# A factorized pair-interaction tower on one core: 31 full blocks in twos in place of 32, with another table of gathers

## The chip, the cores and the metric

The kernel runs on one core of a Trainium2 chip, in float32. The metric is the device time of one execution in microseconds, as the median of several runs; lower is better. The engines are named as the profile names them: PE (matrix multiply), PEld (its weight loads), DVE (elementwise), ACT (activations), POOL (issues the gathers), SP (issues the plain transfers).

## What is computed

For each of 1024 samples, 32 embedding rows of 64 numbers are gathered from 32 tables. Each of the 496 pairs of fields has its own 64x64 matrix, and the pair's value is a bilinear form. The 496 values and 16 dense ones go through an MLP of 512, 256 and 1.

```python
e = jnp.stack([tbl_f[ids[:, f]] for f in range(32)], axis=1)      # (1024, 32, 64)
p, q = e[:, ROW_IDX], e[:, COL_IDX]                               # ROW_IDX < COL_IDX, 496 pairs
z = jnp.einsum('bne,hne,bnh->bn', p, kernel, q)                   # kernel (64, 496, 64)
h = jnp.concatenate([z, dense_ctx], axis=1)                       # (1024, 512)
h = jnp.maximum(h @ W_top1 + b_top1, 0.0)
h = jnp.maximum(h @ W_top2 + b_top2, 0.0)
y = h @ W_top3
```

## The kernel before

The batch is cut into 8 tiles of 128 samples. POOL gathers the 32 fields of a tile into `emb`, one indirect transfer for each field. PE turns fields to `emb_t`, two at a time (the "turns", line 491, copied out of PSUM by DVE at line 408), so that the embedding dimension lies on the partitions: "pair" m is fields 2m and 2m+1, one on the upper 64 partitions and one on the lower 64. A matmul on one half of the partitions and one on the other run side by side.

The 496 pair matrices stay in SBUF (`k_sb`) and are worked off in 32 blocks, each of 16 places: two halves (fields 2m and 2m+1) of 8 slots (the lower fields i). There are two kinds:

- S ("straight") blocks, line 517: the stationary operand is the turned embedding, the pair matrices stream, 512 columns a half. The product with field i (DVE, line 434) goes to one of 5 `prod_s` buffers. Its sums over 64 numbers are made by ACT, one instruction pair for a slot (line 342, 12 of 16 slots), and by DVE for the last four (line 444).
- T ("turned") blocks, line 510: the pair matrices are stationary, and 128 samples stream, 8 times a half. DVE multiplies (line 421) into one of 11 `prod_t` buffers, and PE sums over the partitions with a 0/1 matrix: the "picks", line 532, four blocks at a time.

Each block and each turn takes one of three PSUM slots (`u_ps`). PE may fill a slot when DVE has emptied the one used three before (`slot_free`). DVE multiplies in the order of the blocks, and sums the S block n-1 after it has multiplied block n.

Which lower fields a pair has sets the shape: for m = 0 to 3, 4 to 7 and so on, the last group of 8 fields is cut off by the condition i < j. Before, these cut-off pieces are put together in 8 "ragged" S blocks of two pieces (widths 3 and 5, or 1 and 7), each with 14 real places and 2 filled with zero matrices. So 16 of 512 places are padding.

In between, PE works on the MLP of the tile before. Behind block 5: the last four picks of the tile before, `spread_straight` (line 558) and turn 1. Behind 9 and 13: the two halves of layer 1 (line 566), and turn 2. Behind 18: layer 2 (line 575). Behind 23 (`SUMS_AT`): the logits (line 585) and the first four picks. Behind 27 (`LATE_SUMS_AT`): the next four, and the first turn of the next tile (`EARLY_TURN_AT`). Behind 31 (`SPREAD_AT`): the next four. ACT copies what the MLP leaves in PSUM, in its own program order between the sums of S blocks: `copy_acc` (347), `copy_spread` (351), `hidden1` (356), `hidden2` (362), `copy_logit` (370). PE's `late_sums` first waits for `y_copied`, which `copy_logit` raises, since picks write over the logits' place.

The gathers are paced by a table: field f of the next tile waits until PE has filled block `GATHER_AT[f]` (the last fields: `OWN_GATHER_AT`, blocks of their own tile), and PE waits at block n+5 (`OWED`) until the gathers due at block n are issued (line 304). In tile 0 the table `FIRST_GATHERS` holds some gathers back until DVE has emptied a given slot, and the turns are finer (`FIRST_PARTS`, `FIRST_TURN_AT`).

```python
    order = ["SS", "TSSTSS", "TSTTSTSTSS", "TSTTSTSTSTSTTT"]
```

Of the kernel before, what the change touches and what calls it, by code (L numbers as in the profile page):

```python
# [41 lines left out]


def plan_blocks():

# [1 line left out]
    blocks = []
    for a in range(GROUPS):
        x, y = ragged(a)
        fulls = [full(GROUP_PAIRS * a + d, c) for d in range(GROUP_PAIRS) for c in range(a)]  # L50
        group = [*fulls[:2 * a], x, *fulls[2 * a:], y]
        if a == GROUPS - 1:

            group = [*fulls[:2 * a], x, *fulls[2 * a:3 * a], y, *fulls[3 * a:]]
        blocks += zip(group, [kind == "T" for kind in order[a]], strict=True)
    assert all(len(b) == 1 and b[0][2] == SLOTS for b, turned in blocks if turned)
    return blocks
# [53 lines left out]
def places(n):  # L111

    out = []
    for half in range(HALVES):
        for m, i0, w, at in BLOCKS[n]:
            out += [(half * SLOTS + at + d, i0 + d, 2 * m + half) for d in range(w) if i0 + d < 2 * m + half]
    return out
# [582 lines left out]
```

How the kernel before makes its waits and increments, by code:

```python
        @block.gpsimd  # L284
        def _(pool):
            pool.wait_ge(first_ids_loaded, 16)
            for t in range(TILES):
                if t == 1:
                    pool.wait_ge(ids_loaded, 16)
                for f in range(FIELDS):
                    parts = PARTS if t else FIRST_PARTS
                    part = next(p for p, (_, stop) in enumerate(parts) if f < 2 * stop)
                    arrived = gathered[t % EMBS][part] if t else first_gathered[part]
                    if t > 0:
                        pool.wait_ge(slot_filled, used(*divmod(gather_at(t, f), NB)))
                    elif f in FIRST_GATHERS:
                        pool.wait_ge(slot_emptied, SLOT_USE[FIRST_GATHERS[f]] + 1)
                    nc.gpsimd.indirect_dma_start(
                        emb[t % EMBS][:, f * EMBED:(f + 1) * EMBED], None, tables[f],
                        bass.IndirectOffsetOnAxis(ap=ids_sb[:, t, f:f + 1], axis=0),
                    ).then_inc(arrived, 16)
                    if t > 0:
                        pool.nop().then_inc(issued, 1)
# [1 line left out]
        @block.sync  # L306
# [8 lines left out]
                    if c == 1 or (c > 1 and c == K_WITH_PART[p - 1]):  # L315
                        first, last = FIRST_PARTS[p]
                        sp.wait_ge(first_gathered[p], 16 * 2 * (last - first))
                    cols = slice(c * K_PER_LOAD * BANK, (c + 1) * K_PER_LOAD * BANK)
# [34 lines left out]
            def hidden1(t):  # L353
                act.wait_ge(mlp_mm, 3 * t + 2)
                for m in range(4):
```

## Time and profile before

| what | before |
|---|---|
| median of 3 runs (lowest, highest) | 408.71 us (408.46, 410.31) |
| the profiled execution: its own time | 408.42 us |
| its span, first to last instruction | 406.6 us |
| PE busy | 377.2 us, 93% |
| DVE busy | 360.1 us, 89% |
| ACT busy | 317.1 us, 78% |
| POOL busy | 242.0 us, 60% |
| granted clock, mean | 0.996 |

The profiled execution lies 1.8 us above its span, and 0.3 us below the median. Busy shares are unions of the instructions' spans. A matmul's end is modelled and overlaps the next one, so the step from one start to the next says what it costs.

### The profile page before, as it was taken

To read this page: it belongs to the slowest core of one execution; us is meant where nothing else is said; L and a number is where in the kernel's file an instruction comes from. 1 tells how busy PE (TensorE), PEld (TensorE's weight loads), DVE (VectorE), ACT (ScalarE), POOL (GpSimd) and SP (SyncE) were. 2 spreads that over 40 slices of the span, in tenths; PEclk is the share of its full clock that TensorE was granted. 3 is DMA by queue.
4 is the path that set the end of the run, shared out by engine and by line. 5 is a ranking of instruction groups with operands and counts; after the bars stand their busy time and mean duration, and the time that the engine had idled before them with its cause. 6 is when DMAs were issued, how large, how long until landed. Compare 5 with 4: busy or idle time off the path is not lost.

```text
span 406.6 us, 13543 instructions
## 1 busy us (share of the span) xinstructions
PE 377.2 (93%) x4528; PEld 274.8 (68%) x4528; DVE 360.1 (89%) x479; ACT 317.1 (78%) x2887; POOL 242.0 (60%) x260
## 2 busy tenths in 40 slices
PE   0468889999999999999999999999999999999997
PEld 0245567587766877687675877677776877678766
DVE  0267999999999999999999999999999999999981
ACT  1167776899859997699859997699959998599972
POOL 5777777777765776467745777457745777500000
PEclk9998999999999999999999999999999999999999
DMA  3576771111110111001100111001100111000000
GB/s 87 180 233 193 256 217 28 28 27 28 28 24 23 28 28 28 18 22 30 29 18 22 27 31 26 21 21 27 30 21 19 29 31 29 16 10 2 2 3 0
DMA packets 14565, 19.53 MB, mean 48 GB/s; under 512 B 7192, under 2 KB 7840, under 8 KB 14496
## 3 DMA queue, kind: packets, MB, share of 16 engines
q0 software_dynamic: 8192, 8.40, 9.1%
q1 hardware_dynamic: 6304, 10.27, 7.9%
q8 instruction: 36, 0.59, 0.6%
q14 instruction: 33, 0.27, 0.2%
HBM read 18.65 MB, written 0.00 MB: 46 GB/s over the span
## 4 chain that ended last, share of the span: by engine, by line
PE 85%; DVE 7%; DMA 3%; POOL 3%; issue 3%; ACT 0%; POOLq 0%
PE u_ps L510 28%; PE u_ps L517 27%; PE side_ps L532 14%; PE side_ps L566 7%; DVE prod_t L421 4%; PE side_ps L575 3%; PE u_ps L491 3%; POOL emb L299 3%; DVE prod_s L434 2%; DMA emb<-tbl,ids_sb 2%; PE u_ps L593 1%; PE side_ps L585 1%; PE side_ps L558 1%; DVE h L444 1%; PE u_ps L607 0%
## 5 line engine op out<-in xcount | busy, mean ns | idle before, releaser
L342 ACT ACTIVATE prod_s<-prod_s 128x64 f32<-128x64 f32 x1408 | 297.5, 403 | 79.1 <-DVE prod_s L434 78.3
L299 POOL DMA_INDIRECT emb<-tbl,ids_sb x256 | 241.8, 945 | 114.8 <-issue 54.8
L342 ACT ACTIVATION_READ_ACCUMULATOR prod_s<-prod_s 128x1 f32 x1408 | 279.8, 317 | 0.0
L434 DVE TENSOR_TENSOR prod_s<-u_ps,emb 128x640 f32<-128x640 f32 (+4 forms) x192 | 157.3, 859 | 15.3 <-PE u_ps L517 15.3
L421 DVE TENSOR_TENSOR prod_t<-u_ps,emb_t 128x1024 f32<-128x1024 f32 x128 | 154.7, 1214 | 6.3 <-PE u_ps L510 6.3
L510 PEld LDWEIGHTS u_ps<-emb_t,k_sb 64*128 64x128 f32 x2048 | 130.0, 189 | 44.8 <-issue 22.8
L517 PE MATMUL u_ps<-k_sb,emb_t 64*128 64x512 f32 (+4 forms) x768 | 140.1, 481 | 2.8 <-DVE emb_t L408 1.6
L510 PE MATMUL u_ps<-emb_t,k_sb 64*128 64x128 f32 x2048 | 137.3, 277 | 5.5 <-DVE prod_t L421 2.5
L517 PEld LDWEIGHTS u_ps<-k_sb,emb_t 64*128 64x128 f32 x768 | 60.5, 192 | 25.9 <-issue 14.9
L532 PE MATMUL side_ps<-prod_t,pick_sb 128*32 128x256 f32 x1024 | 63.3, 382 | 0.0
L444 DVE TENSOR_REDUCE h<-prod_s 128x4 f32<-128x256 f32 x128 | 52.1, 407 | 0.0
L532 PEld LDWEIGHTS side_ps<-prod_t,pick_sb 128*32 128x32 f32 x1024 | 32.0, 109 | 18.6 <-DVE prod_t L421 0.2
L408 DVE COPY emb_t<-u_ps 128x512 f32<-128x512 f32 (+2 forms) x28 | 21.3, 762 | 16.6 <-PE u_ps L491 15.7
L491 PE MATMUL u_ps<-id_sb,emb 64*128 64x64 f32 x256 | 14.3, 237 | 18.8 <-DMA emb<-tbl,ids_sb 18.6
L566 PEld LDWEIGHTS side_ps<-h_t,w_sb 128*128 128x128 f32 x224 | 26.1, 191 | 6.2 <-ACT h_t L351 5.3
L491 PEld LDWEIGHTS u_ps<-id_sb,emb 64*128 64x128 f32 x256 | 10.5, 142 | 27.8 <-issue 18.1
L566 PE MATMUL side_ps<-h_t,w_sb 128*128 128x128 f32 x224 | 28.7, 281 | 0.0
L575 PE MATMUL side_ps<-h_t,w_sb 128*128 128x128 f32 x112 | 14.4, 281 | 0.0
L575 PEld LDWEIGHTS side_ps<-h_t,w_sb 128*128 128x128 f32 x112 | 13.0, 191 | 0.8
L356 ACT ACTIVATE h_t<-side_ps,b_sb 128x128 f32<-128x128 f32 x28 | 8.5, 447 | 0.0
L351 ACT ACTIVATE h_t<-side_ps 128x512 f32<-128x512 f32 x7 | 6.7, 961 | 0.0
L362 ACT ACTIVATE h_t<-side_ps,b_sb 128x128 f32<-128x128 f32 x14 | 5.5, 536 | 0.0
(23 smaller groups left out, 33.5 us busy)
## 6 DMA issues: line engine op xcount, KB each, us to landing
k_sb<-k_pairs SPq DMA_DIRECT2D x16, 512.0 KB, 4.6
emb<-tbl,ids_sb POOLq DMA_INDIRECT x256, 2.4
w_sb<-w SPq DMA_DIRECT2D x1, 1024.0 KB
w_sb<-w SPq DMA_DIRECT2D x1, 512.0 KB
h<-dense SPq DMA_DIRECT2D x8, 8.0 KB
out<-y_row SPq DMA_DIRECT2D x8, 0.5 KB
ids_sb<-ids SPq DMA_DIRECT2D x1, 112.0 KB, 2.4
id_sb<-ident SPq DMA_DIRECT2D x1, 64.0 KB, 2.3
```

Of the source, the lines that this page charges most:

```text
L299: nc.gpsimd.indirect_dma_start(emb[t % EMBS][:, f * EMBED:(f + 1) * EMBED], None, tables[f], bass.IndirectOffsetOnAxis(ap=ids_sb[:, t, f:f ...
L342: done = nc.scalar.activation(slot, slot, ACT.Copy, accum_out=acc_ps[:, t % 2, column:column + 1])
L408: nc.vector.tensor_copy(emb_t[t % 2][:, first:last, :].rearrange("p m (h b) -> p m h b", h=HALVES), turned_half[:, :last - first]).then_in ...
L421: done = nc.vector.tensor_tensor(prod_t[at % TRING][:].rearrange("p (h x) -> p h x", h=HALVES), u, low.unsqueeze(1).to_broadcast([P, HALVE ...
L434: done = nc.vector.tensor_tensor(product[:, :, cols], u[:, :, cols], low.unsqueeze(1).to_broadcast([P, HALVES, w * EMBED]), ALU.mult)
L444: nc.vector.tensor_reduce(h0[t][:, column:column + ON_DVE], product[:, cols].rearrange("p (n e) -> p n e", e=EMBED), AX_X, ALU.add,).then_ ...
L491: done = nc.tensor.transpose(u[:, at:at + P // 2], emb[t % EMBS][rows, 2 * m * EMBED:(2 * m + 2) * EMBED], id_sb[rows, rows])
L510: done = nc.tensor.matmul(u[:, half * BANK + d * P:half * BANK + (d + 1) * P], k_sb[rows, n * BANK + d * P:n * BANK + (d + 1) * P], emb_t[ ...
L517: done = nc.tensor.matmul(u[:, half * BANK + s * EMBED:half * BANK + (s + w) * EMBED], emb_t[t % 2][rows, m], k_sb[rows, n * BANK + s * EM ...
L532: done = nc.tensor.matmul(side_ps[quad:quad + QUAD, :T_CHUNKS].rearrange("p c b -> p (c b)"), pick_sb[:, 30 - 2 * place:62 - 2 * place], p ...
L566: done = nc.tensor.matmul(side_ps[:, m], w1_sb[:, c, m * P:(m + 1) * P], h0_t[:, c], start=(c == 0), stop=(c == 3))
L575: done = nc.tensor.matmul(side_ps[:, m], w2_sb[:, c, m * P:(m + 1) * P], h1_t[:, c], start=(c == 0), stop=(c == 3))
```

## The change

It does these things:

- The plan has 31 blocks, all of whose 16 places are real. The pairs (2m, 2m+1), which lie within one "pair" m, are taken out of the ragged blocks and make one block of their own, `DIAGONAL`: 16 matmuls of 64 columns, each with its own stationary operand. The others of the cut-off pieces make 6 blocks of two pieces (widths 2 and 6, or 4 and 4). So there are 15 S blocks (8 full, 6 of two pieces, the diagonal) and 16 T blocks, before 16 and 16.
- The kinds come in twos: STTSTTS STTSSTTSS STTSSTTSSTTSSTT.
- ACT sums 12 slots of each S block (before 12 of a full one and 10 of a ragged one): 180 a tile, before 176.
- `prod_t` has 13 buffers (before 11), `emb` 2 (before 3).
- `GATHER_AT`, `OWN_GATHER_AT`, `FIRST_GATHERS` and `FIRST_TURN_AT` are new. The early turn and `late_sums` stand behind block 26 (before 27), the third picks behind 30 (before 31).

```diff
+def ragged(*pieces):
+
+    block, at = [], 0
+    for m in pieces:
+        first = m // GROUP_PAIRS * GROUP
+        block.append((m, first, 2 * m - first, at))
+        at += 2 * m - first
+    assert at == SLOTS
+    return block
...
+DIAGONAL = [(2 * s + half, s, half) for half in range(HALVES) for s in range(SLOTS)]
...
-    order = ["SS", "TSSTSS", "TSTTSTSTSS", "TSTTSTSTSTSTTT"]
...
+    blocks = [
+        ragged(1, 3), *fulls(4), *fulls(5), ragged(2, 6), *fulls(6), *fulls(7), ragged(5, 7),
+        *fulls(8), *fulls(9), *fulls(10), *fulls(11), ragged(9, 11),
+        *fulls(12), *fulls(13), *fulls(14)[:1], ragged(10, 14), *fulls(14)[1:],
+        *fulls(15)[:1], ragged(13, 15), DIAGONAL, *fulls(15)[1:]]
+    order = "STTSTTS" "STTSSTTSS" "STTSSTTSSTTSSTT"
...
-TRING = 11
-EMBS = 3
...
-GATHER_AT = [6, 6, 7, 8, 8, 9, 9, 10, 11, 11, 12, 14, 14, 15, 16, 16, 17, 18, 18, 19, 20, 20, 21, 24, 25, 28, 29]
-OWN_GATHER_AT = [0, 1, 1, 2, 3]
-FIRST_GATHERS = {16: ("turn", 0, 1), 18: ("u", 0, 2), 20: ("turn", 0, 2), 23: ("u", 0, 4), 24: ("u", 0, 5),
-                 27: ("turn", 0, 3), 29: ("u", 0, 6), 31: ("u", 0, 7)}
+TRING = 13
+EMBS = 2
...
+GATHER_AT = [6, 7, 8, 9, 9, 10, 11, 12, 13, 13, 14, 15, 16, 17, 18, 18, 19, 20, 21, 22, 24, 25, 27, 28, 29]
+OWN_GATHER_AT = [0, 1, 2, 3, 4, 6, 7]
 FIRST_GATHERS = {16: ("turn", 0, 1), 18: ("u", 0, 2), 20: ("turn", 0, 2), 23: ("u", 0, 4), 24: ("u", 0, 5),
-                 27: ("turn", 0, 3), 29: ("u", 0, 6), 31: ("u", 0, 7)}
+                 27: ("u", 0, 6), 29: ("turn", 0, 3), 31: ("u", 0, 7)}
...
-FIRST_TURN_AT = {0: 0, 2: 1, 4: 2, 6: 3, 10: 4, 16: 5, 21: 6}
-EARLY_TURN_AT = 27
+FIRST_TURN_AT = {0: 0, 1: 1, 3: 2, 7: 3, 11: 4, 16: 5, 21: 6}
+EARLY_TURN_AT = 26
...
-LATE_SPREAD_AT, HIDDEN1_AT, LATE_HIDDEN1_AT, HIDDEN2_AT, SUMS_AT, LATE_SUMS_AT, SPREAD_AT = 5, 9, 13, 18, 23, 27, 31
-LAST_SPREAD_AT = 29
+LATE_SPREAD_AT, HIDDEN1_AT, LATE_HIDDEN1_AT, HIDDEN2_AT, SUMS_AT, LATE_SUMS_AT, SPREAD_AT = 5, 9, 13, 18, 23, 26, 30
+LAST_SPREAD_AT = 28
...
+                    if BLOCKS[n] is DIAGONAL:
+
+                        by_four = emb[t % EMBS][:].rearrange("p (s f e) -> p f s e", f=4, e=EMBED)
+                        done = nc.vector.tensor_tensor(
+                            product.rearrange("p h (s e) -> p h s e", e=EMBED),
+                            u.rearrange("p h (s e) -> p h s e", e=EMBED), by_four[:, 1:3], ALU.mult)
...
+                if BLOCKS[n] is DIAGONAL:
+                    for m, s, half in sorted(DIAGONAL):
+                        rows = slice(half * EMBED, (half + 1) * EMBED)
+                        done = nc.tensor.matmul(
+                            u[:, half * BANK + s * EMBED:half * BANK + (s + 1) * EMBED], emb_t[t % 2][rows, m],
+                            k_sb[rows, n * BANK + s * EMBED:n * BANK + (s + 1) * EMBED], start=True, stop=True)
+                    done.then_inc(slot_filled, 1)
+                    return
```

On ACT, between two tiles' logits copies, the order before is as follows (`x34` counts slots; L347 is `copy_acc`, L351 the spread's copy, L356 and L362 layers 1 and 2, L370 the logits' copy).

```order
L342 ACTIVATE prod_s,acc_ps<-prod_s 128x64 x42
L347 ACTIVATE h_1<-acc_ps 128x176
L342 ACTIVATE prod_s,acc_ps<-prod_s 128x64 x32
L351 ACTIVATE h_t<-side_ps 128x512
L342 ACTIVATE prod_s,acc_ps<-prod_s 128x64 x44
L356 ACTIVATE h_t<-side_ps,b_sb 128x128 x4
L342 ACTIVATE prod_s,acc_ps<-prod_s 128x64 x34
L362 ACTIVATE h_t<-side_ps,b_sb 128x128 x2
L342 ACTIVATE prod_s,acc_ps<-prod_s 128x64 x24
L370 ACTIVATE y_row<-side_ps 1x128
```

The same piece of ACT in the changed kernel (lines are 9 higher):

```order
L351 ACTIVATE prod_s,acc_ps<-prod_s 128x64 x48
L356 ACTIVATE h_1<-acc_ps 128x180
L351 ACTIVATE prod_s,acc_ps<-prod_s 128x64 x12
L360 ACTIVATE h_t<-side_ps 128x512
L351 ACTIVATE prod_s,acc_ps<-prod_s 128x64 x48
L365 ACTIVATE h_t<-side_ps,b_sb 128x128 x4
L351 ACTIVATE prod_s,acc_ps<-prod_s 128x64 x36
L371 ACTIVATE h_t<-side_ps,b_sb 128x128 x2
L351 ACTIVATE prod_s,acc_ps<-prod_s 128x64 x36
L379 ACTIVATE y_row<-side_ps 1x128
```

Between layer 1's copy and the logits' copy there are now 72 slots, before 58, because block 23, behind which the logits stand, is now an S block itself; between the copies of the spread and of layer 1 there are 48, before 44, and ahead of the spread's 12 instead of 32.

On PE, at the end of a tile, from the early turn (L491) to the picks behind the last block (L532), before:

```order
L491 MATMUL u_ps<-id_sb,emb 128x64 x16
L517 MATMUL u_ps<-k_sb,emb_t 128x64 x2
L517 MATMUL u_ps<-k_sb,emb_t 128x448 x2
L510 MATMUL u_ps<-emb_t,k_sb 128x128 x24
L532 MATMUL side_ps<-prod_t,pick_sb 32x256 x16
```

The same place in the changed kernel (L508 is the turn, L542 a straight block, L525 the diagonal, L535 a turned block, L557 the picks):

```order
L508 MATMUL u_ps<-id_sb,emb 128x64 x16
L542 MATMUL u_ps<-k_sb,emb_t 128x128 x2
L542 MATMUL u_ps<-k_sb,emb_t 128x384 x2
L525 MATMUL u_ps<-k_sb,emb_t 128x64 x16
L535 MATMUL u_ps<-emb_t,k_sb 128x128 x16
L557 MATMUL side_ps<-prod_t,pick_sb 32x256 x16
```

The stretch has four blocks in both, but one turned block has given way to the diagonal, whose 16 matmuls are written singly (a float32 matmul shows in the profile as two instructions).

On DVE, at the start of tile 1, before (blocks 0, 1 and 2, with the sums of block 0 and 1):

```order
L434 TENSOR_TENSOR prod_s<-u_ps,emb 128x2x192
L434 TENSOR_TENSOR prod_s<-u_ps,emb 128x2x320
L434 TENSOR_TENSOR prod_s<-u_ps,emb 128x2x64
L434 TENSOR_TENSOR prod_s<-u_ps,emb 128x2x448
L444 TENSOR_REDUCE h_1<-prod_s 128x4
L421 TENSOR_TENSOR prod_t<-u_ps,emb_t 128x1024
```

and in the changed kernel:

```order
L451 TENSOR_TENSOR prod_s<-u_ps,emb 128x2x128
L451 TENSOR_TENSOR prod_s<-u_ps,emb 128x2x384
L430 TENSOR_TENSOR prod_t<-u_ps,emb_t 128x1024
L461 TENSOR_REDUCE h_1<-prod_s 128x4
L430 TENSOR_TENSOR prod_t<-u_ps,emb_t 128x1024
```

Block 1 is now a turned one; one sum still stands between the products of blocks 1 and 2.

## Rows read from the trace of the kernel before

**Rows 1.** Busy time by engine, one tile: stretch, length, PE, PEld, DVE, ACT, POOL, clock, DMA
```profile
250.07:296.61 46.54, 46.10 (x570) 33.88 (x567) 44.77 (x60) 39.41 (x363) 30.20 (x32) 1.00 0.11 25
```

**Rows 2.** Timeline of PE, one tile: start, length, engine, line, what [idle before]
```profile
250.07 0.71 PE L491 MATMUL u_ps<-id_sb,emb 64*128 64x64 f32 x16
250.62 1.20 PE L517 MATMUL u_ps<-k_sb,emb_t 64*128 64x64 f32 x8
251.65 3.23 PE L510 MATMUL u_ps<-emb_t,k_sb 64*128 64x128 f32 x48
254.81 1.93 PE L532 MATMUL side_ps<-prod_t,pick_sb 128*32 128x256 f32 x32
256.67 2.11 PE L517 MATMUL u_ps<-k_sb,emb_t 64*128 64x192 f32 x16
...
261.94 1.16 PE L510 MATMUL u_ps<-emb_t,k_sb 64*128 64x128 f32 x16 [0.32 <-DVE prod_t L421]
...
265.57 2.05 PE L517 MATMUL u_ps<-k_sb,emb_t 64*128 64x512 f32 x12
...
271.28 2.06 PE L510 MATMUL u_ps<-emb_t,k_sb 64*128 64x128 f32 x32
...
294.74 1.94 PE L532 MATMUL side_ps<-prod_t,pick_sb 128*32 128x256 f32 x32
296.61 0.71 PE L491 MATMUL u_ps<-id_sb,emb 64*128 64x64 f32 x16
```

**Rows 3.** Timeline of DVE: start of a tile, and block 14
```profile
257.86 2.48 DVE L434 TENSOR_TENSOR prod_s<-u_ps,emb 128x384 f32<-128x384 f32 x4 [0.56 <-PE u_ps L517]
260.26 0.41 DVE L444 TENSOR_REDUCE h<-prod_s 128x4 f32<-128x256 f32 x1
260.58 1.21 DVE L421 TENSOR_TENSOR prod_t<-u_ps,emb_t 128x1024 f32<-128x1024 f32 x1
...
278.45 1.21 DVE L434 TENSOR_TENSOR prod_s<-u_ps,emb 128x1024 f32<-128x1024 f32 x1
279.58 1.21 DVE L421 TENSOR_TENSOR prod_t<-u_ps,emb_t 128x1024 f32<-128x1024 f32 x1
```

**Rows 4.** Timeline of PE: blocks 14 and 15, 19 to 23, and the logits
```profile
277.31 1.08 PE L517 MATMUL u_ps<-k_sb,emb_t 64*128 64x512 f32 x4
278.22 1.05 PE L510 MATMUL u_ps<-emb_t,k_sb 64*128 64x128 f32 x16
...
284.97 1.95 PE L510 MATMUL u_ps<-emb_t,k_sb 64*128 64x128 f32 x32
286.76 1.03 PE L517 MATMUL u_ps<-k_sb,emb_t 64*128 64x512 f32 x4
287.69 1.16 PE L510 MATMUL u_ps<-emb_t,k_sb 64*128 64x128 f32 x16
288.78 0.49 PE L585 MATMUL side_ps<-h_t,w_sb 128*1 128x128 f32 x3
```

**Rows 5.** Timeline of ACT: layer 1's copy to the logits' copy, first instructions only
```profile
278.39 1.21 ACT L356 ACTIVATE h_t<-side_ps,b_sb 128x128 f32<-128x128 f32 x4
279.69 0.26 ACT L342 ACTIVATE prod_s<-prod_s 128x64 f32<-128x64 f32 x1
...
284.67 0.34 ACT L342 ACTIVATE prod_s<-prod_s 128x64 f32<-128x64 f32 x1
...
286.64 0.79 ACT L362 ACTIVATE h_t<-side_ps,b_sb 128x128 f32<-128x128 f32 x2
287.14 0.43 ACT L342 ACTIVATE prod_s<-prod_s 128x64 f32<-128x64 f32 x1
...
292.54 0.29 ACT L370 ACTIVATE y_row<-side_ps 1x128 f32<-1x128 f32 x1
```

**Rows 6.** Tile 0: POOL's gather 18, and PE's turn 4 (timelines)
```profile
25.35 0.94 POOL L299 DMA_INDIRECT emb<-tbl,ids_sb  x1 [0.30 <-DVE prod_t L421]
...
37.38 0.34 PE L491 MATMUL u_ps<-id_sb,emb 64*128 64x64 f32 x4 [0.41 <-DMA emb<-tbl,ids_sb]
```

More of the change, by code:

```diff
@@ L35, in full, with fulls @@
     return [(m, SLOTS * c, SLOTS, 0)]
-def ragged(a):
-    m, i = GROUP_PAIRS * a, SLOTS * a
-    return [(m + 1, i, 3, 0), (m + 2, i, 5, 3)], [(m, i, 1, 0), (m + 3, i, 7, 1)]
-def plan_blocks():
-    order = ["SS", "TSSTSS", "TSTTSTSTSS", "TSTTSTSTSTSTTT"]
[L47 to L57, printed above, removed]
+def ragged(*pieces):
[7 more added lines that the diff above has]
+DIAGONAL = [(2 * s + half, s, half) for half in range(HALVES) for s in range(SLOTS)]
+def plan_blocks():
+    def fulls(m):
+        return [full(m, c) for c in range(m // GROUP_PAIRS)]
+    blocks = [
[4 more added lines that the diff above has]
+    order = "STTSTTS" "STTSSTTSS" "STTSSTTSSTTSSTT"
+    plan = list(zip(blocks, [kind == "T" for kind in order], strict=True))
+    assert all(len(b) == 1 and b[0][2] == SLOTS for b, turned in plan if turned)
+    return plan
 PLAN = plan_blocks()
@@ L74, in part_of @@
 def part_of(parts, n):
-    return next(p for p, (_, stop) in enumerate(parts) if max(m for m, _, _, _ in BLOCKS[n]) < stop)
+    return next(p for p, (_, stop) in enumerate(parts) if max(piece[0] for piece in BLOCKS[n]) < stop)
 LOW = SLOTS // 2
@@ L111, in places @@
 def places(n):
[L113 to L117, printed above, removed]
+    if BLOCKS[n] is DIAGONAL:
+        return [(half * SLOTS + s, 2 * m, 2 * m + 1) for m, s, half in DIAGONAL]
+    return [(half * SLOTS + at + d, i0 + d, 2 * m + half)
+            for half in range(HALVES) for m, i0, w, at in BLOCKS[n] for d in range(w)]
 def act_slots(n):
@@ L251, in build @@
         gathered = [[sem(f"gathered{b}_{p}") for p in range(len(PARTS))] for b in range(EMBS)]
-        k_loaded = [sem(f"k_loaded{c}") for c in range(NB // K_PER_LOAD)]
+        k_loaded = [sem(f"k_loaded{c}") for c in range(K_WITH_PART[-1])]
         issued = sem("issued")
@@ L661, in k_by_block @@
 def k_by_block(k):
-    order = np.full((HALVES, NB, SLOTS), PAIRS)
+    blocks = np.empty((HALVES, EMBED, NB, SLOTS, EMBED), k.dtype)
     for n in range(NB):
         for s, i, j in places(n):
-            order[s // SLOTS, n, s % SLOTS] = pair_row(i, j)
-    padded = np.concatenate([k, np.zeros((EMBED, 1, EMBED), k.dtype)], axis=1)
-    return np.concatenate([padded[:, order[half].reshape(-1)].reshape(EMBED, -1) for half in range(HALVES)])
+            pair = k[:, pair_row(i, j)]
+            swapped = BLOCKS[n] is DIAGONAL and s < SLOTS
+            blocks[s // SLOTS, :, n, s % SLOTS] = pair.T if swapped else pair
+    return blocks.reshape(HALVES * EMBED, NB * BANK)
 def kernel(**inputs):
```

5 lines of the change are left out of this document (4 added, 1 removed).

## The prediction

> **What bounds the kernel now.** I read the busy time of one whole tile first, between two early turns. The tiles after the first repeat each other, so one is enough. In it PE is busy 46.10 of 46.54 us, DVE 44.77, ACT 39.41 and POOL 30.20 [rows 1]. A tile's time is thus PE's, but DVE has only 1.8 us to spare: one block less must be found on both. That the two are close also means that the share does not say who waits; the timeline does. Cut at PE's own marks, the tile falls into stretches [rows 2]: blocks 28 to 31 with their picks, 250.62 to 256.67, 6.05 us (A); blocks 0 to 5 with picks, spread and turn, to 265.57, 8.90 us (B); blocks 6 to 9 with half of layer 1, to 271.28, 5.71 us (C); blocks 10 to 27, to the start of the late picks, 294.74, 23.46 us (D); those picks and the early turn, 1.87 + 0.55 us (E). The sum is 46.54. Inside B the reader sees the one place where PE plainly waits: block 5 for DVE, 0.32 us idle at 261.94. There four of six blocks are S, and DVE needs 1.13 us for a product (278.45 to 279.58) and 0.32 for a sum (260.26 to 260.58) where PE needs 0.89 to 0.93 for a block [rows 3, 4]. ACT looks free, but it works in bursts: a slot costs 0.197 us (ten from 284.67 to 286.64), and its sums of blocks 14 to 22 fill nearly all the time between layer 1's copy at 278.39 and the logits' copy at 292.54 [rows 5]. PE needs that copy at 294.74: 1.9 us later.
>
> **The change, stretch by stretch.** Prices on PE from start to start: a turned block 0.89 (two from 284.97 to 286.76), one ahead of PE's own work 1.09 (287.69 to 288.78), a straight one 0.91 to 0.93 (277.31 to 278.22, 286.76 to 287.69) [rows 4]. For a block of two pieces I take 0.95: its columns are those of a full one, with one more pair of loads.
>
> A, now blocks 27 to 30: two pieces, the diagonal, two turned, picks. The diagonal's 16 float32 matmuls are 32 instructions of 64 columns, each with its own load of 128 columns. No row shows such a run. From below: 16 transposes of the same width, each with a load, start within 0.55 us [rows 2], so 32 take 1.10. From above: the block at 250.62 takes 1.03 us; its 448 columns are worth 448/512 of a straight block's 0.91, 0.80, which leaves 0.23 for four 64-column instructions, or 1.84 for 32. I take 1.6, nearer to the second, since its row is of the very same kind of matmul, while a transpose makes do with one pass. A becomes 0.95 + 1.6 + 0.89 + 1.09 + 1.86 = 6.39, **0.34 more**.
>
> Here a rule of the Trainium skill speaks against the change. The page "TensorE: Matmul & The Clock Gate", section "LDWEIGHTS (loading the stationary operand)", has a load cost its columns over 1.2 GHz, however few rows it has: an estimate of 107 ns for 128 columns, so 3.4 us for 32 loads one behind the other, and about 422 us in all. In this trace 16 such loads pass in 0.55 us, 34 ns each, so I do not follow it, and keep it among the rivals.
>
> B: block 5 waits for the slot of block 2, so DVE sets it: from the end of block 0's matmuls 0.23 to DVE's start (278.22 to 278.45), the two pieces 1.20 (half of 257.86 to 260.26), block 1 1.13, block 0's sum 0.32, block 2 1.13 and its last 0.08, then 0.15 until PE starts (DVE's product ends at 261.79, PE starts at 261.94): 4.24 [rows 2 to 4]. PE's four blocks would take 3.62. With block 0 before (0.95) and block 5 to the end of the turn behind it (261.94 to 265.57, 3.63) B is 8.82, **0.08 less**: one sum fewer stands ahead of PE, but two products still do.
>
> C has three straight blocks and a turned one before, two and two after: **no change**.
>
> D is where the removed block should pay. PE alone: two turned blocks go, one straight comes, 23.46 - 1.79 + 0.93 = 22.60. But ACT now has 72 slots between layer 1's copy and the logits' copy, before 58, and PE is back for that copy one block sooner. Count from block 10's start: its matmuls 0.93, 0.23 to DVE, 1.21 its product, 0.03 to ACT; then, with no idle, eight sums of twelve slots (10, 11, 14, 15, 16, 19, 20, 23) at 2.36; layer 1's copy 1.0 and layer 2's 0.50 (two instructions from 286.64 to 287.14, so four take 1.0), the logits' 0.29, and 0.15 back to PE: 23.22 [rows 3 to 5]. PE waits 0.6 us at `late_sums`, and D is 23.22, **0.24 less**. DVE has 17 products, 9 sums and a copy there, some 22.9 us, so it is no bound. What is behind the waiting picks on PE is the early turn and the whole next tile; nothing of it can start.
>
> E is the same. A tile changes by 0.34 - 0.08 - 0.24 = **+0.02 us**, seven of them by 0.1.
>
> Tile 0 has no MLP, and DVE bounds it: a block less is at most a product and a sum, 1.45 us. Against that, gather 18, which starts as a product of DVE ends (25.35), waits for block 2, now the second turned block instead of the first, 1.13 us later; all gathers behind it come later too, and turn 4 already waits for its own at 37.38 [rows 6]. Between 1.45 and 0.3 less; I take 0.9. The end of the last tile pays A once more, 0.34.
>
> At nothing I cost: DVE's strided operand in the diagonal (as many elements as a full block); two more `prod_t` and one fewer `emb` (no product waits for a pick now, and gathers start only at block 6, when the tile before last has long been read); the smaller load of pair matrices; and the table of gathers in full tiles. Its cover is POOL's idle time: a gather every 1.25 us (0.94 and 0.30) is 40 us of 46.5 [rows 1, 6]. Without that cover each missing microsecond of POOL would be one of the tile.
>
> Sum: 408.42 + 0.1 - 0.9 + 0.3 = **408.0 us** by the profiled execution's own time, which is 0.3 below the median. A measurement of this kernel tells about 0.5% (2 us) from no change; this is less.
>
> **Rivals.** *ACT is in time.* If sums or copies go a little faster, or PE and DVE take longer in D, the wait at `late_sums` vanishes, and D is PE's 22.60: 0.6 less a tile, seven times, 403.7 us. For it: the wait is 0.6 of a 23 us chain, 3%. Against: ACT's pitch of 0.197 us a slot is very regular, and the chain was counted without any gap. With the diagonal at 1.10 as well it is 399.7.
>
> *The diagonal is dear* (the other side). If its loads are not hidden behind 64-column matmuls, the diagonal stands on PE in every tile, eight times. A turned block passes a pair of loads in 0.11 us (0.89 / 8): 16 pairs at that pace are 1.8, 409.6 us, still no change; 32 loads one by one at it are 3.5, 423 us. From 1.94 on it decides for slower. The row of transposes speaks against it; that those stream a single pass each leaves it open. The rule cited above belongs here.
>
> *The twos do nothing, and the gathers less.* The runs of two could end DVE's wait in B altogether (0.6 a tile, about 404), or a late gather could hold a turn; I see no row for either.
>
> **How the numbers follow.** My forecast, with ACT late and the diagonal between 1.1 and 1.84: 0.50, of it 0.14 faster, 0.33 the same, 0.03 slower (faster needs a diagonal below 1.43, or more from tile 0). ACT in time: 0.27, of it 0.23 faster and 0.04 the same. The dear diagonal: 0.13, all slower. Anything else: 0.10, of it 0.04 faster, 0.03 the same, 0.03 slower. Together 0.41 faster, 0.40 the same, 0.19 slower. The range goes from ACT in time with a diagonal of 1.25, 401, to a diagonal of 2.1, between its upper bound and the loads one by one, 412. For the forecast alone it is 404 to 410.
>
> **What would show it.** The tile's period between early turns, forecast 46.6. The start-to-start time of the diagonal: 1.6. ACT without idle from block 10's sum to the logits' copy, and PE idle about 0.6 us ahead of the picks behind block 26, released by that copy: if PE does not idle there, the first rival holds. PE's idle at block 5, about 0.6. Tile 0's late picks about 0.9 us earlier. It would be wrong if the diagonal were under 1.4 or over 1.9, or if the picks did not wait.

## The result, and the profile after

The changed kernel takes 419.2 us (median; 418.8 to 419.7) against 408.7 of the kernel before: a ratio of 1.025, 95% interval 1.024 to 1.027. The profiled execution took 418.82 us, with a span of 417.0 (before 406.6). So it is slower by 2.5%, where 408.0 was forecast.

The view of busy time by stretch, over one tile of the changed kernel, cut at the same marks as before (A, B, C, D, and E with the early turn; columns as in [rows 1]):

```profile
257.54:264.00 6.46, 6.46 (x111) 5.15 (x107) 6.01 (x8) 3.80 (x40) 2.83 (x3) 1.00 0.09 18
264.00:272.83 8.83, 8.54 (x127) 6.52 (x124) 8.20 (x11) 6.59 (x63) 4.71 (x5) 1.00 0.09 21
272.83:278.65 5.82, 5.82 (x66) 4.67 (x63) 5.38 (x9) 3.91 (x36) 3.54 (x4) 1.00 0.09 18
278.65:302.53 23.88, 22.67 (x250) 17.02 (x249) 22.73 (x30) 23.12 (x221) 18.09 (x20) 1.00 0.13 28
302.53:304.94 2.41, 2.41 (x49) 1.48 (x50) 1.19 (x2) 2.41 (x24) 1.05 (x2) 1.00 0.15 33
```

PE fills A, C and E, and lacks 0.29 us in B and 1.21 in D. The tile takes 47.40 us, 0.86 more than before [rows 1]. Set beside the forecast:

| stretch | before | forecast | changed |
|---|---|---|---|
| A, blocks 27 to 30 and picks | 6.05 | 6.39 | 6.46 |
| B, blocks 0 to 5, picks, spread, turn | 8.90 | 8.82 | 8.83 |
| C, blocks 6 to 9, half of layer 1 | 5.71 | 5.71 | 5.82 |
| D, block 10 to the late picks | 23.46 | 23.22 | 23.88 |
| E, late picks and early turn | 2.42 | 2.42 | 2.41 |
| late picks of tile 0 (place in the span) | 61.89 | 61.0 | 65.53 |
| late picks of the last tile to the end of the span | 18.8 | 19.1 | 19.7 |

Seven periods of +0.84 on average (5.9 us; the first of them was 46.72 us long before), tile 0 (+3.6) and the last tile (+0.9) make the 10.4 us of span.

The timeline of PE in the changed kernel, at turn 4 of tile 0 and around the diagonal, block 5 and the late picks of a full tile; it answers to [rows 2] and [rows 6] (L508 turns, L542 straight blocks, L525 the diagonal, L535 turned blocks, L557 picks):

```profile
37.80 0.34 PE L508 MATMUL u_ps<-id_sb,emb 64*128 64x64 f32 x4 [0.23 <-DVE prod_t L430]
40.67 2.08 PE L542 MATMUL u_ps<-k_sb,emb_t 64*128 64x512 f32 x4 [2.54 <-DVE emb_t L417]
42.51 3.66 PE L535 MATMUL u_ps<-emb_t,k_sb 64*128 64x128 f32 x32
...
257.54 1.09 PE L542 MATMUL u_ps<-k_sb,emb_t 64*128 64x128 f32 x8
258.47 1.89 PE L525 MATMUL u_ps<-k_sb,emb_t 64*128 64x64 f32 x32
260.20 0.55 PE L535 MATMUL u_ps<-emb_t,k_sb 64*128 64x128 f32 x6
...
264.97 1.95 PE L535 MATMUL u_ps<-emb_t,k_sb 64*128 64x128 f32 x32
...
269.20 1.16 PE L535 MATMUL u_ps<-emb_t,k_sb 64*128 64x128 f32 x16 [0.29 <-DVE prod_t L430]
...
302.53 1.93 PE L557 MATMUL side_ps<-prod_t,pick_sb 128*32 128x256 f32 x32 [1.21 <-ACT y_row L379]
```

The diagonal takes 1.73 us from start to start (258.47 to 260.20). The late picks wait 1.21 us for ACT's copy of the logits, in each of seven tiles. In tile 0 a turn is followed by 2.54 us in which PE waits for DVE's copy of it.

The timeline of ACT in the same tile, from layer 1's copy (L365) over layer 2's (L371) to the logits' (L379), which answers to [rows 5]:

```profile
285.83 1.33 ACT L365 ACTIVATE h_t<-side_ps,b_sb 128x128 f32<-128x128 f32 x4
287.02 0.28 ACT L351 ACTIVATE prod_s<-prod_s 128x64 f32<-128x64 f32 x1
...
294.13 0.94 ACT L371 ACTIVATE h_t<-side_ps,b_sb 128x128 f32<-128x128 f32 x2
294.63 0.58 ACT L351 ACTIVATE prod_s<-prod_s 128x64 f32<-128x64 f32 x1
...
300.16 0.80 ACT L351 ACTIVATE prod_s<-prod_s 128x64 f32<-128x64 f32 x1
...
301.59 0.80 ACT L351 ACTIVATE prod_s<-prod_s 128x64 f32<-128x64 f32 x1
...
301.80 0.66 ACT L379 ACTIVATE y_row<-side_ps 1x128 f32<-1x128 f32 x1
```

The starts keep a pitch of 0.2 us a slot, but the length of one instruction grows from 0.28 to 0.80 us while ACT runs without a break; the logits' copy takes 0.66 us, before 0.29. So the ends are further apart than the starts: from 295.21 (294.63 + 0.58) to 302.39 (301.59 + 0.80) there are 35 slots, 0.205 us each.

Tile 0 on DVE: the copy of turn 4 (L417) and the next product in the changed kernel,

```profile
40.16 0.41 DVE L417 COPY emb_t<-u_ps 128x256 f32<-128x256 f32 x1
42.79 1.22 DVE L451 TENSOR_TENSOR prod_s<-u_ps,emb 128x1024 f32<-128x1024 f32 x1 [2.22 <-PE u_ps L542]
```

and in the kernel before, where the copy of the same turn has a product behind it that does not need it:

```profile
39.17 0.41 DVE L408 COPY emb_t<-u_ps 128x256 f32<-128x256 f32 x1
39.50 1.21 DVE L421 TENSOR_TENSOR prod_t<-u_ps,emb_t 128x1024 f32<-128x1024 f32 x1
```

In the changed kernel PE, then DVE, then PE again wait for each other through a turn that stands right ahead of the block that needs it (turns 3, 4 and 5, ahead of 7, 11 and 16; before, turns 3 to 6 stood two or three blocks ahead).

### The profile page after: what moved, and what is told of

Its sections match the earlier page's. It is cut to its first block, busy times and chain, and to the rows that moved or that the text cites. A ratio compares the mean times of both kernels' runs of the same rounds, so it can differ in the third digit from the quotient of the medians.

```text
span 417.0 us, 13814 instructions
## 1 busy us (share of the span) xinstructions
PE 375.0 (90%) x4656; PEld 283.1 (68%) x4656; DVE 349.9 (84%) x447; ACT 320.7 (77%) x2951; POOL 242.0 (58%) x260
## 4 chain that ended last, share of the span: by engine, by line
PE 43%; ACT 36%; DVE 12%; issue 5%; POOL 3%; DMA 1%; DVEq 0%
ACT prod_s L351 33%; PE side_ps L557 11%; PE u_ps L542 11%; PE u_ps L535 11%; DVE prod_s L451 6%; DVE prod_t L430 4%; PE side_ps L591 3%; PE u_ps L525 3%; POOL emb L308 3%; PE u_ps L508 2%; ACT h_t L365 2%; DVE h L461 1%; DMA emb<-tbl,ids_sb 1%; PE u_ps L618 1%; ACT h_t L371 1%
## 5 line engine op out<-in xcount | busy, mean ns | idle before, releaser
L351 ACT ACTIVATE prod_s<-prod_s 128x64 f32<-128x64 f32 x1440 | 301.2, 427 | 87.8 <-DVE prod_s L451 87.8
L351 ACT ACTIVATION_READ_ACCUMULATOR prod_s<-prod_s 128x1 f32 x1440 | 288.9, 341 | 0.0
L451 DVE TENSOR_TENSOR prod_s<-u_ps,emb 128x1024 f32<-128x1024 f32 (+3 forms) x160 | 137.0, 897 | 25.5 <-PE u_ps L542 24.8
L535 PEld LDWEIGHTS u_ps<-emb_t,k_sb 64*128 64x128 f32 x2048 | 128.9, 192 | 29.8 <-issue 15.1
L535 PE MATMUL u_ps<-emb_t,k_sb 64*128 64x128 f32 x2048 | 134.0, 279 | 4.0 <-DVE prod_t L430 2.1
L542 PE MATMUL u_ps<-k_sb,emb_t 64*128 64x512 f32 (+3 forms) x640 | 118.4, 488 | 8.2 <-DVE emb_t L417 7.9
L542 PEld LDWEIGHTS u_ps<-k_sb,emb_t 64*128 64x128 f32 x640 | 51.7, 190 | 34.5 <-issue 23.8
L557 PE MATMUL side_ps<-prod_t,pick_sb 128*32 128x256 f32 x1024 | 63.3, 382 | 8.6 <-ACT y_row L379 8.5
L557 PEld LDWEIGHTS side_ps<-prod_t,pick_sb 128*32 128x32 f32 x1024 | 32.0, 109 | 27.9 <-ACT y_row L379 9.8
L461 DVE TENSOR_REDUCE h<-prod_s 128x4 f32<-128x256 f32 x120 | 49.0, 408 | 0.0
L417 DVE COPY emb_t<-u_ps 128x512 f32<-128x512 f32 (+2 forms) x28 | 21.4, 763 | 27.2 <-PE u_ps L508 27.0
L508 PE MATMUL u_ps<-id_sb,emb 64*128 64x64 f32 x256 | 14.4, 238 | 19.0 <-DMA emb<-tbl,ids_sb 18.5
L508 PEld LDWEIGHTS u_ps<-id_sb,emb 64*128 64x128 f32 x256 | 10.7, 143 | 27.8 <-issue 19.3
L525 PEld LDWEIGHTS u_ps<-k_sb,emb_t 64*128 64x128 f32 x256 | 15.6, 188 | 2.1
L525 PE MATMUL u_ps<-k_sb,emb_t 64*128 64x64 f32 x256 | 15.2, 268 | 0.0
L443 DVE TENSOR_TENSOR prod_s<-u_ps,emb 128x1024 f32<-128x1024 f32 x8 | 9.8, 1225 | 2.2 <-PE u_ps L525 2.2
```

Source lines behind the costliest of these rows:

```text
L351: done = nc.scalar.activation(slot, slot, ACT.Copy, accum_out=acc_ps[:, t % 2, column:column + 1])
L451: done = nc.vector.tensor_tensor(product[:, :, cols], u[:, :, cols], low.unsqueeze(1).to_broadcast([P, HALVES, w * EMBED]), ALU.mult)
L461: nc.vector.tensor_reduce(h0[t][:, column:column + ON_DVE], product[:, cols].rearrange("p (n e) -> p n e", e=EMBED), AX_X, ALU.add,).then_ ...
L508: done = nc.tensor.transpose(u[:, at:at + P // 2], emb[t % EMBS][rows, 2 * m * EMBED:(2 * m + 2) * EMBED], id_sb[rows, rows])
L525: done = nc.tensor.matmul(u[:, half * BANK + s * EMBED:half * BANK + (s + 1) * EMBED], emb_t[t % 2][rows, m], k_sb[rows, n * BANK + s * EM ...
L535: done = nc.tensor.matmul(u[:, half * BANK + d * P:half * BANK + (d + 1) * P], k_sb[rows, n * BANK + d * P:n * BANK + (d + 1) * P], emb_t[ ...
```

## The experiments

The kernel before took 408.8 to 409.6 us beside these runs; ratios are against it, with their 95% intervals.

| run | us | ratio | tile, us |
|---|---|---|---|
| logits_first | 409.45 | 1.0021 (1.0004 to 1.0038) | 46.12 |
| diagonal_in_two | 413.74 | 1.0129 (1.0099 to 1.016) | 46.67 |
| turns_ahead | 417.31 | 1.0217 (1.0189 to 1.0245) | 47.38 |
| gather_18 | 419.43 | 1.024 (1.0211 to 1.027) | 47.38 |
| holds_dropped | 418.88 | 1.0222 (1.0203 to 1.0241) | 47.39 |
| gathers_before | 419.14 | 1.0231 (1.0216 to 1.0246) | 47.39 |
| five_on_dve | 414.87 | 1.0121 (1.0102 to 1.0141) | 46.76 |
| late_picks_27 | 417.51 | 1.0214 (1.0198 to 1.0231) | 46.98 |
| logits_turns_holds | 406.62 | 0.9937 (0.9922 to 0.9952) | 46.12 |
| early_turn_28 | 406.02 | 0.9936 (0.9919 to 0.9954) | 46.36 |
| turn_28_first | 405.92 | 0.9919 (0.9904 to 0.9934) | 46.11 |

### The logits' copy ahead of one block's sums

```diff
                 for n in range(NB):
+                    if t > 0 and n == SUMS_AT:
+                        copy_logit(t - 1)
                     if not TURNED[n]:
                         sum_block(t, n)
...
-                    if t > 0 and n == SUMS_AT:
-                        copy_logit(t - 1)
```

> The changed kernel, only that ACT copies the logits of the tile before ahead of its sums of block 23 instead of behind them. Theory ACT (PE's wait of 1.21 us ahead of the late picks in each tile is ACT being late with that copy, because its sums of 14 to 23 stand ahead of it): the copy starts some 2.4 us earlier, the wait goes altogether, the stretch from block 10 to the late picks falls from 23.88 to about PE's own 22.7, the period between early turns from 47.40 to 46.2; seven times 1.2, 419.2 - 8.3 = 410.9 us. Rival DVE (DVE is the true bound behind it, with 17 products, 9 sums and a copy in that stretch, and PE would wait for slots instead): the wait moves to other blocks of the same stretch, the period stays above 47.0, the time above 416. Tile 0 unchanged, late picks at 65.5.

Measured: 409.45 us, the tile 46.12. Stretch D in the windows view, and the one wait that is left to PE in a tile:

```profile
273.15:295.74 22.59, 22.59 (x249) 17.01 (x249) 21.44 (x28) 21.83 (x209) 17.11 (x19) 1.00 0.14 28
```
```profile
PE u_ps L535 <- DVE prod_t L430: 0.3, 1, 0.3
```

D falls to 22.59 us, which is PE's own time in it, and nothing takes the place of the wait. The theory of ACT holds, and the theory of DVE falls: one line in ACT's order is worth 1.28 us a tile, 9.0 of the 9.3 us by which the span is shorter (417.0 to 407.7). The other 0.3 are tile 0, which the edit does not touch: its late picks stand at 65.17 in this execution, at 65.53 in that of the changed kernel.

### Less work on ACT, and other work ahead of the wait

```diff
-ON_DVE = 4
+ON_DVE = 5
```

> The changed kernel, only that DVE sums five slots of each straight block in place of four, ACT eleven in place of twelve. Theory ACT (its chain of sums sets the late picks): ACT's eight blocks in the stretch from block 10 take 1.6 us less and DVE's nine sums some 0.7 more, beside PE; PE's wait of 1.21 us goes, the period falls to 46.2 to 46.4, the time to 411 to 412 us. Rival DVE (DVE is the bound next to it): the period stays above 46.9, the time above 415.5.

Measured: 414.87 us, the tile 46.76; both theories missed the number. PE's waits in a tile:

```profile
PE side_ps L557 <- ACT y_row L379: 0.4, 1, 0.4
PE u_ps L535 <- DVE prod_t L430: 0.4, 1, 0.4
```

The timeline of ACT near the end of the chain:

```profile
297.34 0.26 ACT L351 ACTIVATE prod_s<-prod_s 128x64 f32<-128x64 f32 x1 [0.36 <-DVE prod_s L451]
...
299.52 0.29 ACT L379 ACTIVATE y_row<-side_ps 1x128 f32<-1x128 f32 x1
```

The wait falls from 1.21 to 0.42 us. With shorter sums ACT catches up with DVE and stands for its products: part of the chain is then DVE's. And 11 slots behind a break the logits' copy takes 0.29 us again.

```diff
-LATE_SPREAD_AT, HIDDEN1_AT, LATE_HIDDEN1_AT, HIDDEN2_AT, SUMS_AT, LATE_SUMS_AT, SPREAD_AT = 5, 9, 13, 18, 23, 26, 30
+LATE_SPREAD_AT, HIDDEN1_AT, LATE_HIDDEN1_AT, HIDDEN2_AT, SUMS_AT, LATE_SUMS_AT, SPREAD_AT = 5, 9, 13, 18, 23, 27, 30
```

> The changed kernel, only that the late picks stand behind block 27 instead of 26, so that the early turn (0.55 us) and block 27 (0.93) stand ahead of them; ACT's order is untouched. Theory ACT (PE waits 1.21 us for a copy that ends when ACT's sums are done, not for anything of PE's or DVE's): 1.48 us of PE's work covers the wait, the period falls to 46.2, the time to 411 us. Rival (a chain through DVE and the slots holds PE in that stretch anyway): PE's wait moves to block 27 or to the picks behind, the period stays above 47.0, the time above 416.

Measured: 417.51 us, the tile 46.98. The timeline of PE:

```profile
253.10 0.66 PE L508 MATMUL u_ps<-id_sb,emb 64*128 64x64 f32 x16
254.35 1.14 PE L542 MATMUL u_ps<-k_sb,emb_t 64*128 64x128 f32 x8 [0.60 <-DVE prod_t L430]
255.42 1.93 PE L557 MATMUL side_ps<-prod_t,pick_sb 128*32 128x256 f32 x32
```

The wait for ACT is gone, as the theory says, but only 0.42 us of its price come back: PE comes to block 27 earlier than DVE has emptied the slot, and waits there. Here the rival was nearer. So the picks behind block 26 do two things: they need ACT's copy in time, and they are the 1.9 us of PE in which DVE catches up. Of the runs here only the earlier copy gives back the whole wait.

### The price of the diagonal

```diff
-                    for m, s, half in sorted(DIAGONAL):
+                    for half in range(HALVES):
                         rows = slice(half * EMBED, (half + 1) * EMBED)
                         done = nc.tensor.matmul(
-                            u[:, half * BANK + s * EMBED:half * BANK + (s + 1) * EMBED], emb_t[t % 2][rows, m],
-                            k_sb[rows, n * BANK + s * EMBED:n * BANK + (s + 1) * EMBED], start=True, stop=True)
+                            u[:, half * BANK:(half + 1) * BANK], emb_t[t % 2][rows, 15],
+                            k_sb[rows, n * BANK:(n + 1) * BANK], start=True, stop=True)
```

> The changed kernel, but the diagonal's 16 matmuls of 64 columns are two of 512 columns with the embeddings of fields 30 and 31; the values of those 16 pairs are not those of the reference. Theory of a sum (the diagonal costs 1.73 us on PE in place of some 0.93, on the path that sets the end, eight times): the stretch from the early turn to the end of the picks falls from 6.46 to 5.65, the period from 47.40 to 46.6, the time by 6.4 to 412.8 us. Rival (PE gains nothing, since ACT's chain or DVE decide the period anyway): PE waits 0.8 us more ahead of the late picks or at block 5, the period stays at 47.4, the time falls by less than 2 us.

Measured: 413.74 us, the tile 46.67. The timeline of PE:

```profile
251.73 1.94 PE L557 MATMUL side_ps<-prod_t,pick_sb 128*32 128x256 f32 x32 [1.21 <-ACT y_row L379]
...
254.15 1.09 PE L542 MATMUL u_ps<-k_sb,emb_t 64*128 64x128 f32 x8
255.07 1.02 PE L525 MATMUL u_ps<-k_sb,emb_t 64*128 64x512 f32 x4
255.93 2.15 PE L535 MATMUL u_ps<-emb_t,k_sb 64*128 64x128 f32 x32
258.01 1.94 PE L557 MATMUL side_ps<-prod_t,pick_sb 128*32 128x256 f32 x32
```

The block falls from 1.73 to 0.86 us; the two turned blocks behind it take 2.08 instead of 1.93, and 0.73 us a tile remain. The sum's theory holds: what PE saves there comes through whole, although PE still waits 1.21 us for ACT later in the tile, because all of ACT's chain starts earlier too. The diagonal costs nearly as much as two straight blocks (1.73 us against twice 0.91), so taking out a block of padding saved PE only 0.2 us of its own work a tile: it is busy 45.9 us, the sum of the five stretches above, against 46.10 [rows 1].

### Tile 0: turns or gathers

```diff
-FIRST_TURN_AT = {0: 0, 1: 1, 3: 2, 7: 3, 11: 4, 16: 5, 21: 6}
+FIRST_TURN_AT = {0: 0, 1: 1, 3: 2, 7: 3, 10: 4, 14: 5, 20: 6}
```

> The changed kernel, only that in tile 0 turn 4 stands before block 10 instead of 11, turn 5 before 14 instead of 16, turn 6 before 20 instead of 21. Theory of turns (PE and DVE idle through a turn that stands right ahead of the first block that needs it; DVE 2.22 us at turn 4, 1.27 at turn 5): most of these waits go, the late picks of tile 0 come some 2.5 us earlier (63.0 in place of 65.5), the time is about 416.7 us. Theory of gathers (gather 18 left 1.69 us later, so the fields are late): PE waits for the gathers at the earlier places instead, the late picks come less than 1 us earlier, the time stays over 418.2. The period stays at 47.4 by both.

Measured: 417.31 us. The timeline of PE at the end of tile 0:

```profile
62.16 1.93 PE L557 MATMUL side_ps<-prod_t,pick_sb 128*32 128x256 f32 x32
65.66 0.71 PE L508 MATMUL u_ps<-id_sb,emb 64*128 64x64 f32 x16 [1.57 <-DMA emb<-tbl,ids_sb]
```

The late picks come 3.4 us earlier than in the changed kernel, more than expected, so the places of the turns are the main cause of tile 0's delay. Part of it may be the clock: it is at half speed from 40 to 46 us in the trace of the changed kernel, and from 53 to 55 here (see the last section). But 1.57 us are lost at the next turn, which waits for a gather of tile 1. The kernel before has the same wait at this place:

```profile
63.99 0.71 PE L491 MATMUL u_ps<-id_sb,emb 64*128 64x64 f32 x16 [0.16 <-DMA emb<-tbl,ids_sb]
```

So already before, POOL's gathers and not DVE set the end of tile 0, if only by 0.16 us. In the changed kernel gather 18 had lost time, and with it all that follow 1.25 us apart (timeline of POOL):

```profile
27.04 0.94 POOL L308 DMA_INDIRECT emb<-tbl,ids_sb  x1 [2.00 <-DVE prod_t L430]
```

Two runs let the gathers go earlier without touching the turns:

```diff
-FIRST_GATHERS = {16: ("turn", 0, 1), 18: ("u", 0, 2), 20: ("turn", 0, 2), 23: ("u", 0, 4), 24: ("u", 0, 5),
+FIRST_GATHERS = {16: ("turn", 0, 1), 18: ("u", 0, 1), 20: ("turn", 0, 2), 23: ("u", 0, 4), 24: ("u", 0, 5),
```

> The changed kernel, only that in tile 0 gather 18 waits for DVE's product of block 1 instead of block 2. By both theories gather 18 leaves at about 25.4 us instead of 27.04, and those behind it 1.7 earlier. Theory of gathers: all of tile 0 hangs on them, the late picks come some 1.7 us earlier (63.8), the time is 417.5. Theory of turns: only turn 3's wait for its fields (1.06 us at 32.01) can go, and part of that comes back at turn 4, which stands where it stood among DVE's products; the late picks come 0 to 1.1 us earlier, the time is 418.1 to 419.2. The period stays at 47.4 by both.

```diff
-FIRST_GATHERS = {16: ("turn", 0, 1), 18: ("u", 0, 2), 20: ("turn", 0, 2), 23: ("u", 0, 4), 24: ("u", 0, 5),
-                 27: ("u", 0, 6), 29: ("turn", 0, 3), 31: ("u", 0, 7)}
+FIRST_GATHERS = {16: ("turn", 0, 1), 20: ("turn", 0, 2), 29: ("turn", 0, 3)}
```

> The changed kernel, only that in tile 0 no gather is held back by a product of DVE (the run that moved gather 18 alone was not clear: there gather 23 was held too, and PE was late from the first turn on). All gathers leave 1.25 us apart, gather 18 at 25.4, gather 47 at 61.6. Theory of gathers: the late picks of tile 0 come 1.7 us earlier (63.8), the time is 417.5. Theory of turns: DVE's idle time at turns 4 and 5 (2.22 and 1.27 us) stays, the late picks come at 64.4 to 65.5, the time is over 418.1.

Measured: 419.43 and 418.88 us, no gain that can be told. In the profiled executions the late picks come at 67.66 and 66.92, later than either theory had them; both have long stretches at half clock in tile 0 (42 to 48 us, and 34 to 40 with 51 to 53), so their place does not decide. The waits do. In the second run gather 18 leaves early (timeline of POOL), and PE waits as long as in the changed kernel, 7.9 us in the first 70, for DVE's copies of turns (view of PE's waits; lines are one lower there):

```profile
25.44 0.95 POOL L307 DMA_INDIRECT emb<-tbl,ids_sb  x1 [0.30 <-issue]
```
```profile
PE u_ps L541 <- DVE emb_t L416: 7.9, 5, 2.6
```

The theory of turns holds for the changed kernel; with the turns ahead, the gathers are the next bound.

### The table of gathers in the full tiles

```diff
-TRING = 13
-EMBS = 2
+TRING = 11
+EMBS = 3
-GATHER_AT = [6, 7, 8, 9, 9, 10, 11, 12, 13, 13, 14, 15, 16, 17, 18, 18, 19, 20, 21, 22, 24, 25, 27, 28, 29]
+GATHER_AT = [6, 6, 7, 8, 8, 9, 9, 10, 11, 11, 12, 14, 14, 15, 16, 16, 17, 18, 18, 19, 20, 20, 21, 24, 25, 28, 29]
-OWN_GATHER_AT = [0, 1, 2, 3, 4, 6, 7]
+OWN_GATHER_AT = [0, 1, 1, 2, 3]
```

> The changed kernel with the gathers of the full tiles as before: the old table of 27 early and 5 own gathers, three buffers of embeddings, eleven of turned products. My forecast costed this part of the change at nothing, with POOL's idle time as its cover: period 47.4, time within 0.6 us of 419.2. Rival (the gathers hold PE in the changed kernel: its loads show 8.9 us of idle time put down to POOL): the period falls by 0.3 us or more, the time by 2 us or more.

Measured: 419.14 us, the tile 47.39. The new table, the buffer of embeddings that went and the two product buffers that came change nothing here, as costed; the idle time put down to POOL at PE's loads is no wait that counts.

### A version that beats both

The copy, the turns and the holds together (turn 3 ahead of block 6 as well):

```diff
-FIRST_TURN_AT = {0: 0, 1: 1, 3: 2, 7: 3, 11: 4, 16: 5, 21: 6}
+FIRST_TURN_AT = {0: 0, 1: 1, 3: 2, 6: 3, 10: 4, 14: 5, 20: 6}
```

> The changed kernel with the logits' copy ahead of block 23's sums, and in tile 0 turns 3, 4, 5 and 6 ahead of blocks 6, 10, 14 and 20, and no gather held back by a product any more. From the runs before: the copy is worth 1.28 us a tile (9.3 us on the span), the turns 3.4 us in tile 0, of which 1.57 was lost again at the first turn of tile 1, which waited for gather 47. If that loss came from the 1.69 us by which gather 18 was held, it goes here: late picks of tile 0 at about 62, the turn behind them without idle time, period 46.1, time 409.4 - 3.4 = 406.0 us, 2.5 to 3 below the kernel before. If POOL was not the cause, the turn still waits some 1.5 us, and the time is 407.5.

Measured: 406.62 us, 0.6% below the kernel before. The timeline of PE at the end of tile 0:

```profile
59.95 1.93 PE L556 MATMUL side_ps<-prod_t,pick_sb 128*32 128x256 f32 x32
64.11 0.71 PE L507 MATMUL u_ps<-id_sb,emb 64*128 64x64 f32 x16 [2.22 <-DMA emb<-tbl,ids_sb]
```

The time is near the forecast, but the turn does wait, 2.22 us: the late picks come 2 us earlier than expected and the gathers cannot follow. At 64.11 the turn stands where it stood in the kernel before (63.99): that is POOL's pace. Work of tile 0 can fill the wait:

```diff
-EARLY_TURN_AT = 26
+EARLY_TURN_AT = 28
```

> The version with the logits' copy ahead, turns ahead and no holds, only that the first turn of the next tile stands behind block 28 instead of 26. There PE waited 2.22 us at 64.11 for gather 47, the one place of tile 0 where it still waits for POOL; blocks 27 and 28 (0.93 and 1.73 us) now lie in that time. Theory POOL (that wait is a gather's, once): the wait goes, the other tiles keep their 46.1, the time falls by 2.2 to 404.4 us. Rival (DVE's copy of the turn, 1.2 us, now stands ahead of the products of blocks 29 and 30, and the picks behind block 30 wait for these in every tile): the period rises by 0.3 or more, and the time does not fall below 406.

Measured: 406.02 us. Both theories are right in part. The wait is gone (timeline of PE, tile 0), but the period rises by 0.24 us, six times:

```profile
59.91 1.93 PE L556 MATMUL side_ps<-prod_t,pick_sb 128*32 128x256 f32 x32
61.78 1.14 PE L541 MATMUL u_ps<-k_sb,emb_t 64*128 64x128 f32 x8
...
64.48 0.67 PE L507 MATMUL u_ps<-id_sb,emb 64*128 64x64 f32 x16
```

So the later place was given to tile 0 alone (the same index stands in two more places):

```diff
+EARLY_TURN_AT = [28] + [26] * (TILES - 1)
...
-                    if n == EARLY_TURN_AT and t + 1 < TILES:
+                    if n == EARLY_TURN_AT[t] and t + 1 < TILES:
```

> As the run before with the early turn behind block 28, but in tile 0 alone; the other tiles have it behind block 26 again. The two traces together say that the later place gave 2.0 us in tile 0 and took 0.24 us in each of six tiles. If both are right and add up, the period is 46.12 again, the span 404.8 - 2.0 = 402.8, the time 404.6 us, 1.0% below the kernel before. If the 2 us of tile 0 are lost again in tile 1 (its later gathers are late too), the time stays at 406 to 406.6.

Measured: 405.92 us, a ratio of 0.9919 (0.9904 to 0.9934), the best of all kernels here, but 1.3 us above what was expected. The period is 46.11, as it should be. In the profiled execution the late picks of tile 0 start a microsecond later than in the run before, although the two programs are the same up to there:

```profile
60.91 1.93 PE L556 MATMUL side_ps<-prod_t,pick_sb 128*32 128x256 f32 x32
```

The two traces part at block 3, which takes 1.87 us from start to start (27.16 to 29.03), and 0.97 in the run before (27.38 to 28.35); by block 7 PE is 1.0 us behind. The timeline of PE in this run:

```profile
27.16 2.08 PE L541 MATMUL u_ps<-k_sb,emb_t 64*128 64x256 f32 x8 [0.58 <-DVE emb_t L416]
29.03 2.57 PE L534 MATMUL u_ps<-emb_t,k_sb 64*128 64x128 f32 x32
```

In both, PE goes at about half its usual pace up to there (two turned blocks span 3.8 us at 22, 1.95 later); here it kept that pace through block 3 and into block 4. The view gives a full clock there, so why stays open. Tile 0 thus moves by about 1 us from one execution to the next, and the last two versions cannot be told apart by their medians.

## Why the prediction was wrong

It was 10.8 us too low (418.82 against 408.0 for the profiled execution). Of that, rounded, 4.6 come from D (seven times 0.66), 4.5 from tile 0, 1.3 from A, B, C and E, and 0.6 from the last tile, whose two blocks ahead of the third picks, one of them now the diagonal, take 2.80 us (399.19 to 401.99), before 2.07.

**D, the wait at `late_sums`: the mechanism was right, the price of ACT's sums in it was not.** The chain ran as I wrote it, and PE waited for ACT. By its links, forecast and measured: block 10's start to layer 1's copy 7.12 and 7.18; that copy to the next sum 1.00 and 1.19 (DVE's product of block 14, 1.2 us long, starts only at 285.76); three blocks of sums 7.08 and 7.11; layer 2 0.50 and 0.50; three blocks 7.08 and 7.17; the logits' copy 0.29 and 0.66; back to PE 0.15 and 0.07. Together 23.22 and 23.88. The largest miss is the copy. I took a row that stands 12 slots behind a break of ACT, and set it at the end of an unbroken run. The break, on ACT in the kernel before:

```profile
290.16 0.26 ACT L342 ACTIVATE prod_s<-prod_s 128x64 f32<-128x64 f32 x1 [0.27 <-DVE prod_s L434]
```

The term behind it is the slot. I priced it at 0.197 us, the pitch of the starts; in the changed kernel the ends are 0.205 us apart. PE waits for an end, and for 72 slots the difference is an estimated 0.6 us, nearly all of D's 0.66. The row I took had the sign of it: the length of a sum grows from 0.34 us at 284.67 to 0.43 at 287.14 [rows 5]. The forecast had a rival for a chain that runs faster, *ACT in time*, and none for one that runs slower; since PE's own work in D is 22.6 us, a chain 0.66 us longer doubles the wait of 0.6.

**What I did not ask** is why the copy stood behind those sums at all. ACT's order puts it behind block 23, and the change made that block straight. `logits_first` shows that this place, and no lack of ACT's time, cost 1.28 us a tile: ACT has the same 39.8 us of work in both.

**Tile 0: the step "DVE bounds it" failed.** I credited DVE with a block less, 0.9 us. There DVE did not bound the end: in the kernel before, the turn at 63.99 had waited 0.16 us for POOL's gather, so no block less could make it earlier. And the new places of the turns, which I took as given, made PE and DVE wait through each turn: the late picks came 3.6 us later, of which moving turns 4, 5 and 6 ahead gave back 3.4. The row with turn 4 that I cited shows a wait for a gather [rows 6]; I read it as a small addition, where the question was which turns have other blocks between them and their first use.

**A** came out as summed, with the diagonal at 1.73 for 1.6, between my bounds. *The diagonal is dear* asked for 1.94. A pair of its instructions, one on each half of the partitions, takes 0.108 us (1.73 / 16), the pace of 0.11 that I had read from a turned block and left among the rivals. The Trainium skill ("TensorE: Matmul & The Clock Gate", section "LDWEIGHTS (loading the stationary operand)") has a load cost its columns over 1.2 GHz, an estimate of 107 ns for 128 columns. The pair agrees with that only if the two halves load side by side, which no run here tried; the transposes, 0.069 us a pair (16 in 0.55 us [rows 2]), stay below it even so. I had counted the 32 loads one behind the other, 3.4 us, twice what was measured.

**B** was right in sum and in its path: block 5 starts 4.23 us behind the end of block 0's matmuls (264.97 to 269.20), forecast 4.24. I had named 0.6 us of idle time there as a sign; the view shows 0.29 (before 0.32 [rows 2]), since it counts from block 4's modelled end and I counted from start to start. The twos left this wait as it was. **C** was 0.11 longer than forecast. Most of it, 0.07, is the turned block that now stands ahead of layer 1 (the last two blocks take 1.91 us, 274.76 to 276.67, before 1.84): I had a higher price for a turned block ahead of PE's own work, 1.09, and left it out here. That the new table of gathers costs nothing in full tiles is confirmed by `gathers_before`. The rival *ACT in time* gave D as 22.60; with the copy moved it is 22.59.
